# A matrix centred along its rows, so that the second normalisation has a constant mean

## What was changed

The rows of M are centred: the two combining operations that write a quarter of M also sum its rows, DVE turns the two sums into a shift (minus the row's mean), and the shift is added when M is split into halves. A row of `w_ring` then always has the mean LIFT. The operation per tile that made the negative mean is gone, and so is the sum that DVE took beside `w_ring`; ACT subtracts a constant before it squares, and its scale of 1/sqrt(512) makes the sum a variance, so that one of the four small POOL operations for two tiles is gone too. The bound by which M is scaled is doubled. The factors of the first normalisation are still made for each tile, by the same four operations. The diff, without declarations:

```diff
...
             def high_m(i):
-                act.wait_ge(s_pair, 2 * KT + i + 1)
-                nc.scalar.activation(m_hi[:, i], m_sb[:, i], ACT.Copy).then_inc(s_m_hi, 1)
+                act.wait_ge(s_mshift, i + 1)
+                nc.scalar.activation(m_hi[:, i], m_sb[:, i], ACT.Identity,
+                                     bias=m_shift[:, i:i + 1]).then_inc(s_m_hi, 1)
...
             def squares(n, k):
-                act.wait_ge(s_negmu, n + 1)
+                act.wait_ge(s_w, n + 1)
                 if before(n, 2):
                     act.wait_ge(s_sq, n - 1)
-                nc.scalar.activation(gsum_sb[:, k % 2], w_ring[:, k], ACT.Square, bias=negmu[:, k:k + 1],
+                nc.scalar.activation(gsum_sb[:, k % 2], w_ring[:, k], ACT.Square, bias=c_squares[:],
+                                     scale=1.0 / float(np.sqrt(D)),
                                      accum_out=vsum[:, k:k + 1]).then_inc(s_sq, 1)
...
+            pool.memset(c_neglift[:], -LIFT)
+            pool.memset(c_squares[:], -LIFT / float(np.sqrt(D)))
             pool.memset(c_lift[:], LIFT)
-            pool.memset(c_epsd[:], LN_EPS * D)
-            pool.memset(c_rootd[:], float(np.sqrt(D)))
+            pool.memset(c_eps2[:], LN_EPS)
             pool.memset(c_half[:], -0.5).then_inc(s_pool_const, 1)
...
-            def lifted_bias(n, k):
-
-                c = slice(k % 4, k % 4 + 1)
+            def normalise_factors(n, k):
+
+                c = slice(k, k + 1)
+                pool.wait_ge(s_baggr, n + 1)
+                pool.tensor_tensor(veps[:, c], mv[:, k, 1:2], c_eps4[:, 0:1], ALU.add).then_inc(s_bveps, 1)
+                pool.wait_ge(s_bveps, n + 1)
+                pool.tensor_tensor(rstd[:, c], veps[:, c], c_half[:, 0:1], ALU.pow).then_inc(s_brstd, 1)
                 pool.wait_ge(s_brstd, n + 1)
-                pool.tensor_tensor(scaled_mean[:, c], mv[:, k % 4, 0:1], rstd[:, c],
-                                   ALU.mult).then_inc(s_bmr, 1)
+                pool.tensor_tensor(scaled_mean[:, c], mv[:, k, 0:1], rstd[:, c], ALU.mult).then_inc(s_bmr, 1)
                 pool.wait_ge(s_bmr, n + 1)
-                pool.tensor_tensor(lift_bias[:, c], c_lift[:], scaled_mean[:, c],
+                pool.tensor_tensor(lift_bias[:, c], c_lift[:, 0:1], scaled_mean[:, c],
                                    ALU.subtract).then_inc(s_blift, 1)
-
-            def minus_mean(n, k):
-                pool.wait_ge(s_w, n + 1)
-                pool.tensor_tensor(negmu[:, k:k + 1], wsum[:, k:k + 1], c_mean[:],
-                                   ALU.mult).then_inc(s_negmu, 1)
 
             def scale_and_bias(m, k):
 
                 c = slice(k, k + 2)
                 pool.wait_ge(s_sq, m * 2 + 2)
-                pool.tensor_tensor(var2[:, c], vsum[:, c], c_epsd[:], ALU.add).then_inc(s_var2, 1)
+                pool.tensor_tensor(var2[:, c], vsum[:, c], c_eps2[:], ALU.add).then_inc(s_var2, 1)
                 pool.wait_ge(s_var2, m + 1)
-                pool.tensor_tensor(rnorm2[:, c], var2[:, c], c_half[:], ALU.pow).then_inc(s_rnorm2, 1)
-                pool.wait_ge(s_rnorm2, m + 1)
-                pool.tensor_tensor(rstd2[:, c], rnorm2[:, c], c_rootd[:], ALU.mult).then_inc(s_rstd2, 1)
+                pool.tensor_tensor(rstd2[:, c], var2[:, c], c_half[:], ALU.pow).then_inc(s_rstd2, 1)
                 pool.wait_ge(s_rstd2, m + 1)
-                pool.tensor_tensor(nbias2[:, c], negmu[:, c], rstd2[:, c], ALU.mult).then_inc(s_nb2, 1)
+                pool.tensor_tensor(nbias2[:, c], c_neglift[:], rstd2[:, c], ALU.mult).then_inc(s_nb2, 1)
 
             def slot(n, k, v):
                 if exists(n + 3):
-                    rstd_of(n + 3, (k + 3) % 8, s_baggr, s_bveps, s_brstd, c_eps4)
-                    lifted_bias(n + 3, (k + 3) % 8)
-                if exists(n - 2):
-                    minus_mean(n - 2, (k - 2) % 8)
+                    normalise_factors(n + 3, (k + 3) % 4)
...
+                wait_own(nc.vector.tensor_scalar(bias_max[:], bias_max[:], 2.0, None, ALU.mult))
...
-                wait_own(nc.vector.scalar_tensor_tensor(m_bound[:], w_sums_all[:, 0:1], 2.0 / D, bias_max[:],
+                wait_own(nc.vector.scalar_tensor_tensor(m_bound[:], w_sums_all[:, 0:1], 4.0 / D, bias_max[:],
...
+                if q < 2 * KT:
+                    nc.vector.scalar_tensor_tensor(dst[:, 0:HALF], odd[:, 0:HALF], ratio[sign], even, ALU.mult,
+                                                   ALU.add)
+                    nc.vector.scalar_tensor_tensor(dst[:, HALF:D], odd[:, HALF - 2:0:-1], ratio[-sign],
+                                                   even[:, HALF - 2:0:-1], ALU.mult, ALU.add).then_inc(done, 1)
+                else:
+                    sums = m_sums[:, q - 2 * KT]
+                    nc.vector.scalar_tensor_tensor(dst[:, 0:HALF], odd[:, 0:HALF], ratio[sign], even, ALU.mult,
+                                                   ALU.add, accum_out=sums[:, 0:1])
+                    wait_own(nc.vector.scalar_tensor_tensor(
+                        dst[:, HALF:D], odd[:, HALF - 2:0:-1], ratio[-sign], even[:, HALF - 2:0:-1], ALU.mult,
+                        ALU.add, accum_out=sums[:, 1:2]))
+                    nc.vector.sem_inc(done, 1)
+                    nc.vector.tensor_scalar(m_shift[:, q - 2 * KT:q - 2 * KT + 1], sums[:, 0:1], sums[:, 1:2],
+                                            -1.0 / D, ALU.add, ALU.mult).then_inc(s_mshift, 1)
...
             def low_m(i):
                 dve.wait_ge(s_m_hi, i + 1)
-                nc.vector.tensor_tensor(m_lo[:, i], m_sb[:, i], m_hi[:, i],
-                                        ALU.subtract).then_inc(s_msplit, 1)
+                nc.vector.scalar_tensor_tensor(m_lo[:, i], m_sb[:, i], m_shift[:, i:i + 1], m_hi[:, i], ALU.add,
+                                               ALU.subtract).then_inc(s_msplit, 1)
...
                 nc.vector.scalar_tensor_tensor(w_ring[:, k], ps_g[k % 2][:], unscale[:, 3:4],
-                                               norm_sb[:, k % 4], ALU.mult, ALU.add,
-                                               accum_out=wsum[:, k:k + 1]).then_inc(s_w, 1)
+                                               norm_sb[:, k % 4], ALU.mult, ALU.add).then_inc(s_w, 1)
...
```

More of the change, by code:

```diff
@@ L167, in build @@
         lift_bias = sb("lift_bias", [P, 4])
-        c_lift = sb("c_lift", [P, 1])
+        c_lift = sb("c_lift", [P, 2])
         c_eps = sb("c_eps", [P, 1])
-        c_eps4 = sb("c_eps4", [P, 1])
+        c_eps4 = sb("c_eps4", [P, 2])
         c_half = sb("c_half", [P, 2])
-        wsum = sb("wsum", [P, 8])
-        negmu = sb("negmu", [P, 8])
+        m_sums = sb("m_sums", [P, KT, 2])
+        m_shift = sb("m_shift", [P, KT])
+        c_neglift = sb("c_neglift", [P, 2])
+        c_squares = sb("c_squares", [P, 1])
         vsum = sb("vsum", [P, 8])
         var2 = sb("var2", [P, 8])
-        rnorm2 = sb("rnorm2", [P, 8])
         rstd2 = sb("rstd2", [P, 8])
-        c_mean = sb("c_mean", [P, 1])
-        c_epsd = sb("c_epsd", [P, 2])
-        c_rootd = sb("c_rootd", [P, 2])
+        c_eps2 = sb("c_eps2", [P, 2])
         nbias2 = sb("nbias2", [P, 8])
@@ L265, in build @@
         s_msplit = sem("m_split")
+        s_mshift = sem("m_centred")
         s_high = sem("scan_high_half")
@@ L295, in build @@
         s_w = sem("b_w")
-        s_negmu = sem("b_negmu")
         s_sq = sem("b_squares")
         s_var2 = sem("b_var2")
-        s_rnorm2 = sem("b_rnorm2")
         s_rstd2 = sem("b_rstd2")
@@ L620, in _ @@
             pool.memset(c_eps4[:], LN_EPS / 4)
-            pool.memset(c_mean[:], -1.0 / D)
+            pool.memset(c_neglift[:], -LIFT)
+            pool.memset(c_squares[:], -LIFT / float(np.sqrt(D)))
             pool.memset(c_lift[:], LIFT)
-            pool.memset(c_epsd[:], LN_EPS * D)
-            pool.memset(c_rootd[:], float(np.sqrt(D)))
+            pool.memset(c_eps2[:], LN_EPS)
             pool.memset(c_half[:], -0.5).then_inc(s_pool_const, 1)
```

## What the kernel has to compute

```python
# x: (8, 2048, 512) float32
xn    = layernorm(x) * ln_gamma + ln_beta
delta = sigmoid(xn @ w_delta + b_delta)            # 16 states
B_t   = xn @ w_in + b_in
gate  = sigmoid(xn @ w_gate + b_gate)              # 512 x 512
h_t   = tanh(h_{t-1} * delta_t @ A + B_t)          # along the sequence
x     = layernorm(x + ((h @ C) * gate + x))
y     = real(ifft(fft(x) @ (w_freq_real + 1j * w_freq_imag))) + bias
out   = layernorm(x + y)
```

## The kernel as it stood

| | |
|---|---|
| median of 3 runs | 955.33 us (955.02 to 956.43) |
| the profiled execution | 954.58 us, span 952.8 us |
| busy, share of the span | PE 97%, PEld 54%, DVE 79%, ACT 59%, POOL 54% |
| chain that ended last | PE 48%, POOL 34%, issue 8%, DVE 5% |
| largest POOL lines of the chain | L676 12%, L634 7%, L700 4%, L683 2%, L632 2% |
| granted TensorE clock, mean | 0.998 of full speed |
| transfers `x_sb<-x`, issue to landing, median | 6.9 us |

### One profiled run, no edit

One profiled execution on the slowest core, in us unless ns is written; L12 is line 12 of the kernel. 1 busy time (PEld: TensorE's weight loads), 2 busy tenths in 40 slices (PEclk: granted clock), 3 DMA queues, 4 the chain that ended last, 5 costly groups with the idle time before them and its releaser, 6 DMA issues.

```text
span 952.8 us, 19703 instructions
## 1 busy us (share of the span) xinstructions
PE 919.6 (97%) x5748; PEld 513.0 (54%) x5748; DVE 755.5 (79%) x1616; ACT 561.2 (59%) x1047; POOL 515.0 (54%) x1313
## 2 busy tenths in 40 slices
PE   6999999999999999999989999999999999999996
PEld 3555555555555555556775555454545454545453
DVE  6988788887888878888578887878787878787874
ACT  2533333333333333345474788888888888888887
POOL 1422222222222222232217888888888888888884
PEclk9999999999999999999999999999999999999999
DMA  9444455444554445532406576676766666767653
GB/s 328 137 141 146 156 176 176 137 149 155 176 176 137 147 157 176 176 133 93 174 1 174 179 248 233 223 244 223 235 222 240 224 238 221 238 225 239 223 176 133
DMA packets 89483, 175.84 MB, mean 185 GB/s; under 512 B 3057, under 2 KB 5361, under 8 KB 89458
## 3 DMA queue, kind: packets, MB, share of 16 engines
q1 hardware_dynamic: 89024, 175.00, 55.0%
q10 hardware_dynamic: 434, 0.54, 0.2%
HBM read 106.45 MB, written 67.11 MB: 182 GB/s over the span
## 4 chain that ended last, share of the span: by engine, by line
PE 48%; POOL 34%; issue 8%; DVE 5%; ACT 1%; DMA 1%; POOLq 1%; DVEq 0%
POOL x_sb L676 12%; PE bank L1164 12%; PE bank L1167 12%; PE bank L1165 12%; POOL rstd L634 7%; PE bank L1154 6%; POOL rnorm L700 4%; POOL scaled_mean L683 2%; POOL veps L632 2%; PE bank L1209 2%; PE bank L1188 1%; POOL lift_bias L686 1%; POOL rstd L702 1%; POOL nbias L704 1%; PE bank L1191 1%
## 5 line engine op out<-in xcount | busy, mean ns | idle before, releaser
L913 DVE SCALAR_TENSOR_TENSOR lo_sb<-bank,hi_sb 128x512 f16<-128x512 f32 x256 | 176.7, 690 | 84.0 <-ACT hi_sb L443 65.0
L443 ACT ACTIVATE hi_sb<-bank 128x512 f16<-128x512 f32 x128 | 76.4, 597 | 263.8 <-PE bank L1154 263.8
L632 POOL TENSOR_TENSOR veps<-mv,c_eps 128x1 f32<-128x1 f32 x256 | 49.4, 193 | 315.3 <-DVE mv L894 315.3
L1164 PE MATMUL bank<-z_sb,hi_sb 128*128 128x512 f16 x512 | 193.8, 379 | 9.3 <-DVE w_ring L1085 8.2
L1164 PE MATMUL bank<-wg_hi,hi_sb 128*128 128x512 f16 x512 | 194.0, 379 | 1.6 <-ACT hi_sb L443 0.8
L1165 PE MATMUL bank<-wg_lo,hi_sb 128*128 128x512 f16 x512 | 194.0, 379 | 0.0
L1165 PE MATMUL bank<-z_sb,hi_sb 128*128 128x512 f16 x512 | 193.9, 379 | 0.0
L676 POOL TENSOR_TENSOR x_sb<-x_sb,gate_sb 128x512 f32<-128x512 f32 x128 | 163.5, 1277 | 12.1 <-DVE gate_sb L1073 11.3
L1154 PE MATMUL bank<-cst,norm_sb 128*128 128x128 f32 x1024 | 158.7, 278 | 10.0 <-DVE norm_sb L907 8.2
L634 POOL TENSOR_TENSOR rstd<-veps,c_half 128x1 f32<-128x1 f32 x256 | 139.6, 545 | 20.1
L1079 DVE BATCH_NORM_STATS2 bn<-x_sb 128x6 f32<-128x512 f32 x128 | 88.5, 691 | 67.7 <-POOL x_sb L676 67.6
(11 more groups left out here) (158 smaller groups left out, 1215.9 us busy)
## 6 DMA issues: line engine op xcount, KB each, us to landing
x_sb<-x SPq DMA_DIRECT2D x63, 1024.0 KB, 6.9
gate_dram<-gate_sb SPq DMA_DIRECT2D x32, 1024.0 KB, 5.4
gate_sb<-gate_dram SPq DMA_DIRECT2D x32, 1024.0 KB, 5.3
out<-out_sb SPq DMA_DIRECT2D x31, 1024.0 KB, 5.3
h_rep<-fourier_constants SPq DMA_DIRECT2D x2, 514.0 KB, 12.8
x_sb<-x SPq DMA_DIRECT2D x2, 512.0 KB, 6.5
w_ring<-w_gate SPq DMA_DIRECT2D x2, 512.0 KB, 6.3
w_re_sb<-w_freq_real SPq DMA_DIRECT2D x1, 1024.0 KB, 12.2
```

What stands on the lines that cost most here:

```text
L913: nc.vector.scalar_tensor_tensor(lo_sb[:, k % 2].rearrange("p t r -> p (t r)"), ps_t[k % 2][:], ROW_SCALE, hi_sb[:, k % 2].rearrange("p t ...
L1164: nc.tensor.matmul(dst, hi_sb[:, k % 2, t], w_hi[:, t], start=(t == 0), stop=False)
```

## Timing with the edit

Faster: a run takes 1.7% less time than it did.

The changed kernel takes 938.45 us (median of 4 runs, 938.15 to 938.85) against 955.17 us (954.54 to 956.43) before: a ratio of 0.9828, with a 95% interval of 0.9816 to 0.984. The profiled execution has a span of 937.1 us, against 952.8.

What follows compares the result with a forecast made beforehand. The prediction took POOL's sequence to bound the second pass, with PE taking over after the change. Its terms summed as 955.3 - 20 - 0.4 + 1 + 2 = 938 us, between 934 and 944 in 8 of 10 cases.

Steps and rivals of the forecast that it cites:

- That POOL and not TensorE was the bound: Second pass, about 516 to 926 us: POOL's own sequence, 6.81 us for two tiles without waits, sets the pace, not PE.
- That the dropped POOL work is 0.55 us for two tiles: POOL in the second pass: twice the negative mean at 0.14 us and one multiplication at 0.27 us go, leaving 6.26 us.
- That TensorE takes over at 3.24 us a tile, so that only part of the saving pays: Second pass: POOL would need 3.13 us a tile, PE 3.24, so only 3.41 - 3.24 = 0.17 us a tile is gained.
- The 20 us of the second pass: Second pass: a gain of 0.17 us a tile over 121 tiles, about 20 us.
- The 2 us left for slots in which TensorE still waits: Second pass: 2 us added because POOL's margin over PE is only 0.11 us a tile and loads of x come closer.
- The preparation: Before the second pass, on DVE: row sums and shifts of M and the later start of its split add about 1 us.
- The end of the kernel: Last chain of the kernel: the same two POOL operations leave it, a gain of about 0.4 us.
- The rival that the loads of x would hold the pass at 3.41 us: Second pass: another wait keeps 3.41 us a tile, nothing is gained, and preparing M adds 2 us: 957 us; no own chance given.

## Looking back

### Why the prediction was right, and where its terms were off

The main cause: POOL, the GpSimd engine, was the bound of the second pass, and the change took 0.55 us out of the 6.81 us that its instruction sequence needed for two tiles. With 6.26 us it is quicker than TensorE, which needs 2 x 3.24 = 6.48 us, and the pace of the pass went from 3.41 to 3.24 us a tile. With the two dropped POOL operations put back in the changed kernel, one on constants that nobody reads and one as a multiplication by 1, the sequence took 6.81 us again and the kernel 956.65 us: all of the 17 us was gone.

- **That POOL and not TensorE was the bound** was right. Whole-span busy shares said otherwise: TensorE 97%, VectorE 79%, POOL 54%. In 150 us of the second pass POOL was busy for 134.47 us (90%), ScalarE for 123.44 and VectorE for 120.48, and POOL's instructions followed one another without a wait. The Trainium skill, "Perfetto Trace Analysis", section "Identifying the Most-Contended Engine", names the engine with the highest occupancy as the one to work on and warns against matmul busy time as a measure of how near TensorE is to its limit. Within the second pass this case agrees, POOL's 90% being the highest beside TensorE's; over the whole span, TensorE left aside, the rule would have picked VectorE, and with VectorE's dropped row sum put back the changed kernel took 938.5 us, as without it.
- **That the dropped POOL work is 0.55 us for two tiles**, twice 0.14 and 0.27, was right: 6.81 became 6.26. These are distances between starts; the records give 0.19 us to each operation. The Trainium skill, "Perfetto Trace Analysis", section "GPSIMD Engine Instruction", says to time GpSimd by the spacing of starts and not by the reported span. The trace agrees: the sum of the three records, 3 x 0.19 = 0.57, happens to be near, but each record is off by 0.05 to 0.08 us, in opposite directions.
- **That TensorE takes over at 3.24 us a tile, so that only part of the saving pays**, was right. After the change all of the pass but its last few tiles ran at 3.24 us a tile. With one more POOL operation taken out the time stayed at 937.9 us. With only the multiplication put back POOL needed 6.53 us, 0.05 above TensorE's 6.48, a tile took 3.27 us, and the kernel lost 2.5 of its 17 us.
- **The 20 us of the second pass were too many.** The term took 121 tiles at 3.41 us, from 516 to 926 us. The pass gained 17.9 us, and 17.9 / 0.17 is about 105 tiles that were held. In the trace the pass has 128 tiles, up to 944 us, and the first 17 were already at TensorE's pace of 3.24 us in the kernel before, though POOL ran at 6.81 us for two tiles from about 529 us. POOL was ahead then: its lead over TensorE fell from 17.93 us at the 10th tile to 16.95 at the 16th, 0.33 for every two tiles, and from there on TensorE had to wait. With only the multiplication put back, where POOL's deficit is about a sixth of that, the lead lasted up to the 43rd tile. The tiles that the lead covered were not in the term.
- **The 2 us left for slots in which TensorE still waits were not needed.** POOL did come up against its loads of x, as feared, but only as idle time of its own (9.5 us in 300, 21.4 with one more operation gone); TensorE kept its 3.24 us a tile. The 2 us made up for the 20 that should have been 18.
- **The preparation cost twice its term.** 1 us was put down for the row sums, the shifts and the later split of the matrix; between the last tile of the first pass and the first of the second it was 2.1 us, of which about 0.7 us is a fall of TensorE's clock (below): in the one execution of a kernel with centred rows that kept its clock it was 1.4 us. The centring alone, with the old second pass, made the kernel 0.28% slower (0.18% to 0.38%).
- **The end of the kernel** gained 0.5 us, where 0.4 was said.

With the sizes that the runs showed: 955.2 - 17.9 - 0.5 + 2.1 = 938.9 us, against 938.45 measured and 938 predicted. The figure owes part of its closeness to terms that erred in opposite directions: 2 us too much for the pass, 2 us for waits that did not come, 1 us too little for the preparation.

The rival that the loads of x would hold the pass at 3.41 us (957 us) did not come about. That ScalarE no longer waits for the mean, 25.6 us of waits in 300 us before, bought nothing: ScalarE was free of that wait in the kernel with the POOL work put back too, and that one took 956.65 us.

### What to carry to other kernels

Read the bound stage by stage, and by the pace of an engine's own sequence (the distance of equal instructions, with no wait in between), not by busy shares of the span: tiny operations on one or two columns, 0.14 to 0.79 us each from start to start, took more than half of POOL's sequence and made an engine with a share of 54% the bound. A saving on that engine pays until the next one's pace is reached, here 0.17 of 0.28 us a tile; look up that second pace before work is put into more. And count only those tiles that are really held: at the start of a stage, an engine that is ahead hides its deficit until its lead is used up, here for 17 of 128 tiles.

### What else the runs showed

TensorE's clock fell for about three microseconds between the passes in the changed kernel. TensorE had just gone without a matmul for 1.70 us. Its timeline in the kernel after, the end of that idle time and the first tile of the second pass, and then two windows (after the busy times of the five engines stands the granted clock, as a share of full speed):

```profile
513.19 0.66 PE L1158 MATMUL bank<-cst,norm_sb 128*128 128x128 f32 x4 [1.70 <-ACT norm_sb L586]
...
519.12 1.03 PE L1171 MATMUL bank<-z_sb,lo_sb 128*128 128x512 f16 x4
```
```profile
514.00:515.00 1.00, 0.91 (x3) 0.01 (x1) 0.82 (x2) 1.00 (x2) 0.84 (x4) 0.50 0.36 88
...
516.00:517.00 1.00, 1.00 (x5) 0.39 (x4) 1.00 (x3) 0.61 (x2) 0.92 (x3) 0.50 1.06 403
```

A granted clock of 0.50 is the lower level, 1.2 GHz. The changed kernel with one more POOL operation taken out (937.9 us) does the same work between the passes and had the same idle time there, but kept the full clock:

```profile
513.13 0.66 PE L1156 MATMUL bank<-cst,norm_sb 128*128 128x128 f32 x4 [1.70 <-ACT norm_sb L586]
...
518.39 1.03 PE L1169 MATMUL bank<-z_sb,lo_sb 128*128 128x512 f16 x4
```
```profile
514.00:518.00 4.00, 3.08 (x17) 1.35 (x15) 3.79 (x8) 2.42 (x4) 3.61 (x9) 1.00 0.74 262
```

So after the same idle time the clock fell in one execution and not in the other. Five of the six profiled executions of kernels with centred rows show the fall, each after 1.69 to 1.70 us without a matmul; the kernel before went without one for 1.13 us at this place and kept its clock. The length of one idle time does not settle it: in the kernel after, an earlier one of 2.06 us, up to 500.91 us, was followed by no fall, while one of 2.04 us in the kernel with both POOL operations put back was (0.66 from 500 to 505 us). From the end of the 1.70 us to the first tile the execution with the fall took 5.93 us and the other 5.26, so the dip cost about 0.7 us; I had put no term down for it.
